# The query stages of three cross-attention layers rebuilt on 64-column tiles in a whole-decoder kernel

### What is the reference?

```python
# layer 0
q_hk = (hidden_q @ Wq.T).reshape(b, s, H, K)
q_big = jnp.einsum('bshk,hkq->bshq', q_hk, w_kc_q)
...
q_r = jnp.einsum('bshq,hqr->bhsr', q_big, W_qr)
k_r = jnp.einsum('bld,hdr->bhlr', kv_rope, W_kr)
scores = jnp.einsum('bhsr,bhlr->bhsl', q_r, k_r)
attn = jax.nn.softmax(scores, axis=-1)
ctx_c = jnp.einsum('bhsl,bld->bhsd', attn, kv_rope)
ctx_lat = jnp.einsum('bhsd,hkd->bshk', ctx_c, w_kc_kv)
out = ctx_lat.reshape(b, s, H * K) @ Wo.T
# layers 1 and 2: the same with, before q_r,
q_big = _apply_rope(q_big, sin_q[None, :, None, :], cos_q[None, :, None, :])
```

### What was edited?

- The second copy of q_hh is no longer a second set of 64 matmul columns: TensorE makes 64 columns, and ScalarE writes them twice (`high`), to both halves of the partitions.
- In the rotating stages the absorbed queries of token half n go to partitions 64 n to 64 n + 63 of one bank, in four float32 matmuls of 64 columns that alternate between the halves; q_rot has two buffers, w2 three, and the absorbed products of both halves stand together behind the next head's product.
- In the plain stage two heads share one product with x (128 columns = 2 x 64). W_qr W_kr is folded into w_kc_q first (`fold_in`, from a transposed copy of w_kc_q that is loaded as `kct`), and the result is combined with Wq (`combine`), each in 64 columns. Weights have four buffers, and merging, folding and combining run three, two and one head ahead.
- The rows W_kr are loaded and merged once, not twice, and the loops over heads are written out.

The core of the diff; lines taken out are left away here, the functions before stand above.

```diff
...
+    def got(self, row, bank):
+        return self.k.banks[DL * row:DL * (row + 1), bank, 0:NT].rearrange("p (b s) -> p b s", b=4)
+    def at(self, row, h, n):
+        return slice(DL * row, DL * (row + 1)), slice(4 * n, 4 * n + 4), slice(h * S, (h + 1) * S)
+    def high(self, act, h, n, row, bank, scale):
+        for to in (row, 1 - row):
+            act.activation(self.k.q_hh[self.at(to, h, n)], self.got(row, bank), ACT.Copy, scale=scale)\
+               .then_inc(self.sem["high"], 1)
+    def low(self, dve, t, h, n, row, bank, scale):
+        k = self.k
+        dve.wait_ge(self.sem["high"], 2 * t + 2)
+        dve.scalar_tensor_tensor(k.q_l[self.at(1, h, n)], self.got(row, bank), scale, k.q_hh[self.at(row, h, n)],
+                                 ALU.mult, ALU.subtract).then_inc(self.sem["low"], 1)
...
+        raw = q.sb("raw", [P, PLAIN_BUFFERS, D + DL + D])
+        kct = q.sb("kct", [CH, PLAIN_BUFFERS, 2, HK])
+        rkr = q.sb("rkr", [R, PLAIN_BUFFERS, CQ + DL])
+        w2 = q.sb("w2", [CH, 2, 2, DL])
+        fold = q.sb("fold", [HK, 2, DL])
+        w0_h, w0_l = q.sb("w0_h", [P, 2, DC, 2 * DL], F16), q.sb("w0_l", [P, 2, DC, 2 * DL], F16)
...
+        def product_of(s):
+            return ((s - 1) // 2, (s - 1) % 2) if 1 <= s <= H else None
+        def product_bank(p, n):
+            return 4 + 2 * (p % 2) + n
...
+                for h in range(PLAIN_BUFFERS, H):
+                    sp.wait_ge(sem["combined"], h - PLAIN_BUFFERS + 1)
+                    load(sp, h)
...
+                def merge(h):
+                    j = h % PLAIN_BUFFERS
+                    pe.wait_ge(sem[f"loaded{j}"], 48 * (h // PLAIN_BUFFERS + 1))
+                    if h >= 1:
+                        pe.wait_ge(sem["copied"], h)
+                    for c in range(2):
+                        pe.matmul(k.banks[0:CH, 1, c * DL:(c + 1) * DL], rkr[:, j, c * CH:(c + 1) * CH],
+                                  rkr[:, j, CQ:CQ + DL], start=True, stop=True)
+                    row = h % 2
+                    pe.matmul(k.banks[DL * row:DL * (row + 1), 2, 0:D], raw[:, j, D:D + DL], raw[:, j, D + DL:],
+                              start=True, stop=True).then_inc(sem["merged"], 1)
+                def fold_in(h):
+                    j = h % PLAIN_BUFFERS
+                    pe.wait_ge(sem["copied"], h + 1)
+                    if h >= 1:
+                        pe.wait_ge(sem["kept"], h)
+                    for c in range(2):
+                        ins = pe.matmul(k.banks[:, 0, 0:DL], kct[:, j, c, :], w2[:, h % 2, c, :], start=c == 0, stop=c == 1)
+                    ins.then_inc(sem["folded"], 1)
+                def combine(h):
+                    j = h % PLAIN_BUFFERS
+                    pe.wait_ge(sem["kept"], h + 1)
+                    if h >= 1:
+                        pe.wait_ge(sem["w_low"], h)
                     for c in range(DC):
...
+                        ins = pe.matmul(k.banks[:, 3, c * DL:(c + 1) * DL], raw[:, j, c * P:(c + 1) * P], fold[:, h % 2, :],
+                                        start=True, stop=True)
                     ins.then_inc(sem["combined"], 1)
...
+                def products(p, n):
+                    pe.wait_ge(sem["w_low"], 2 * p + 2)
+                    if p == 0:
+                        pe.wait_ge(sem["x_low"], n + 1)
+                    if p >= 2:
+                        pe.wait_ge(sem["low"], 4 * (p - 2) + 2 * n + 2)
+                    three_products(pe, k.banks[:, product_bank(p, n), 0:NT],
+                                   [w0_h[:, p % 2, c, :] for c in range(DC)], [w0_l[:, p % 2, c, :] for c in range(DC)],
+                                   [q.x_h[:, c, n * NT:(n + 1) * NT] for c in range(DC)],
+                                   [q.x_l[:, c, n * NT:(n + 1) * NT] for c in range(DC)]).then_inc(sem["big"], 1)
+                merge(0)
+                merge(1)
+                fold_in(0)
+                merge(2)
+                fold_in(1)
+                combine(0)
+                for s in range(H + 1):
+                    if s + 3 < H:
+                        merge(s + 3)
+                    if s + 2 < H:
+                        fold_in(s + 2)
+                    if s + 1 < H:
+                        combine(s + 1)
+                    if product_of(s):
+                        products(*product_of(s))
             @block.scalar
             def _(act):
...
+                def copy_merged(h):
+                    act.wait_ge(sem["merged"], h + 1)
+                    if h >= 2:
+                        act.wait_ge(sem["folded"], h - 1)
+                    act.copy(w2[:, h % 2, :, :], k.banks[0:CH, 1, 0:2 * DL].rearrange("p (c q) -> p c q", c=2))
+                    row = slice(DL * (h % 2), DL * (h % 2 + 1))
+                    act.copy(k.wvo[row, h // 2, :], k.banks[row, 2, 0:D]).then_inc(sem["copied"], 1)
+                def keep(h):
+                    act.wait_ge(sem["folded"], h + 1)
+                    if h >= 2:
+                        act.wait_ge(sem["combined"], h - 1)
+                    act.copy(fold[:, h % 2, :], k.banks[:, 0, 0:DL]).then_inc(sem["kept"], 1)
+                def high_w(h):
+                    p, j = h // 2, h % 2
+                    act.wait_ge(sem["combined"], h + 1)
+                    if p >= 2:
+                        act.wait_ge(sem["big"], 2 * (p - 2) + 2)
+                    act.activation(w0_h[:, p % 2, :, j * DL:(j + 1) * DL],
+                                   k.banks[:, 3, 0:DC * DL].rearrange("p (c q) -> p c q", c=DC), ACT.Copy,
                                    scale=W_SCALE).then_inc(sem["w_high"], 1)
...
+                def highs(p, n):
+                    act.wait_ge(sem["big"], 2 * p + n + 1)
+                    for row in range(2):
+                        q.high(act, 2 * p + row, n, row, product_bank(p, n), OUT_SCALE)
+                copy_merged(0)
+                copy_merged(1)
+                q.split_x_high(act, 0)
+                keep(0)
+                copy_merged(2)
+                q.split_x_high(act, 1)
+                keep(1)
+                high_w(0)
+                for s in range(H + 2):
+                    if product_of(s - 1):
+                        highs(*product_of(s - 1))
+                    if s + 3 < H:
+                        copy_merged(s + 3)
+                    if s + 2 < H:
+                        keep(s + 2)
+                    if s + 1 < H:
+                        high_w(s + 1)
             @block.vector
             def _(dve):
...
+                def low_w(h):
+                    p, j = h // 2, h % 2
+                    dve.wait_ge(sem["w_high"], h + 1)
+                    at = (slice(0, P), p % 2, slice(0, DC), slice(j * DL, (j + 1) * DL))
+                    dve.scalar_tensor_tensor(w0_l[at], k.banks[:, 3, 0:DC * DL].rearrange("p (c q) -> p c q", c=DC),
+                                             W_SCALE, w0_h[at], ALU.mult, ALU.subtract).then_inc(sem["w_low"], 1)
+                def lows(p, n):
+                    for row in range(2):
+                        q.low(dve, 4 * p + 2 * n + row, 2 * p + row, n, row, product_bank(p, n), OUT_SCALE)
                 dve.memset(k.q_hh[:, :, Q:], 0.0).then_inc(sem["padded"], 1)
...
+                q.split_x_low(dve, 0)
+                q.split_x_low(dve, 1)
+                low_w(0)
+                for s in range(H + 2):
+                    if product_of(s - 1):
+                        lows(*product_of(s - 1))
+                    if s + 1 < H:
+                        low_w(s + 1)
...
+        w2 = q.sb("w2", [CH, W2_BUFFERS, 2, DL])
+        q_rot = q.sb("q_rot", [CH, 2, 2, 2, NT])
...
+                def absorbed(h):
+                    pe.wait_ge(sem["rotated"], 2 * h + 2)
+                    pe.wait_ge(sem["copied"], h + 1)
+                    if h >= 1:
+                        pe.wait_ge(sem["low"], 2 * h)
                     for half in range(2):
+                        for n in range(2):
+                            ins = pe.matmul(k.banks[DL * n:DL * (n + 1), 7, 0:NT], w2[:, h % W2_BUFFERS, half, :],
+                                            q_rot[:, h % 2, n, half, :], start=half == 0, stop=half == 1)
                     ins.then_inc(sem["absorbed"], 1)
...
+                for h in range(H):
+                    if h + 1 < H:
+                        compressed(h + 1, 0)
+                    if h + 2 < H:
+                        merge(h + 2)
+                    if h + 1 < H:
+                        compressed(h + 1, 1)
+                    absorbed(h)
...
+                for h in range(H):
+                    if h + 2 < H:
+                        high_w(h + 2)
+                        copy_merged(h + 2)
+                    act.wait_ge(sem["absorbed"], h + 1)
                     for n in range(2):
+                        q.high(act, h, n, n, 7, 1.0)
...
+                        pool.wait_ge(sem["taken"], 2 * h + n + 1)
```

(223 more changed lines are left out.)

87 lines of the change are left out of this document (23 added, 64 removed).

### Where does the old version spend its time?

How to read it: one execution, slowest core, us unless ns; L and a number is a source line. 1 busy time by engine, 2 the same in 40 slices (tenths; PEclk the granted TensorE clock), 3 DMA queues, 4 the chain that set the end, 5 groups by cost and what they waited for, 6 DMA issues and landing times. The chain is left out here.

```text
span 2877.9 us, 40259 instructions
## 1 busy us (share of the span) xinstructions
PE 2458.1 (85%) x13670; PEld 1256.5 (44%) x13670; DVE 1738.6 (60%) x2665; ACT 1071.8 (37%) x1794; POOL 1393.1 (48%) x774
## 2 busy tenths in 40 slices
PE   2789899996998989799999598989799998573678
PEld 2445244443555556344444354556244443341344
DVE  5644666653666756666662566766666662459665
ACT  2344344442444422144444243422244443333343
POOL 4330699893000544299899000544398887014320
PEclk9979899997999989799999699989799999785779
DMA  2012000000221011000000121021000000201011
GB/s 66 16 47 60 1 1 1 1 1 32 61 60 52 6 53 56 0 1 1 1 1 1 43 61 47 1 62 46 0 1 1 1 1 1 66 29 19 17 32 47
DMA packets 68587, 71.37 MB, mean 25 GB/s; under 512 B 33878, under 2 KB 49842, under 8 KB 67990
## 3 DMA queue, kind: packets, MB, share of 16 engines
q1 hardware_dynamic: 68446, 69.52, 8.6%
HBM read 66.65 MB, written 2.69 MB: 24 GB/s over the span
## 5 line engine op out<-in xcount | busy, mean ns | idle before, releaser
L1111 POOL TENSOR_TENSOR L_xattn_total_w<-L_xattn_total_w,L_xattn_pr 128x800 f32<-128x800 f32 x432 | 812.9, 1882 | 99.5 <-ACT L_xattn_pr L1238 39.1
L1266 DVE TENSOR_REDUCE L_xattn_top<-banks 128x2 f32<-128x964 f32 (+1 forms) x420 | 477.4, 1137 | 357.2 <-PE banks L1124 352.5
L1238 ACT ACTIVATE L_xattn_pr<-banks 128x800 f32<-128x800 f32 x528 | 416.6, 835 | 584.7 <-PE banks L1160 584.6
L1171 PE MATMUL banks<-L_xattn_pr,kv_tok 128*64 128x400 f32 x2112 | 417.5, 513 | 0.0
L1157 PE MATMUL banks<-L_xattn_q_hh,kv_hl 128*128 128x400 f16 x1152 | 295.8, 338 | 0.0
L1160 PE MATMUL banks<-L_xattn_q_l,kv_h 128*128 128x400 f16 x1152 | 292.2, 335 | 0.0
L401 POOL MEMSET L_attn_v<- 100x4096 f32 x3 | 10.6, 3517 | 493.3 <-POOLq L120 493.3
L1124 PE MATMUL banks<-kv_hl,L_xattn_q_hh 64*128 64x482 f16 x498 | 196.4, 411 | 43.6 <-DVE L_xattn_top L1260 21.7
L1521 PE MATMUL banks<-L_ffn_src_h,L_ffn_gu_h 128*128 128x400 f16 x584 | 197.7, 339 | 14.4 <-DVE L_ffn_src_l L1670 14.4
L1289 DVE RECIPROCAL banks<-banks 128x100 f32<-128x100 f32 x192 | 134.8, 752 | 108.1 <-PE banks L1184 108.1
L1171 PEld LDWEIGHTS banks<-L_xattn_pr,kv_tok 128*64 128x64 f32 x2112 | 126.2, 136 | 167.6 <-issue 114.0
(11 more groups left out here) (261 smaller groups left out, 4528.9 us busy)
## 6 DMA issues: line engine op xcount, KB each, us to landing
L_ffn_gu<-in_L_ffn_gu SPq DMA_DIRECT2D x73, 256.0 KB, 2.7
L_xattn_raw<-in_L_xattn_raw SPq DMA_DIRECT2D x48, 384.0 KB, 3.1
L_ffn_dn<-in_L_ffn_dn SPq DMA_DIRECT2D x65, 128.0 KB, 2.0
L_xattn_rkr<-in_L_xattn_rkr SPq DMA_DIRECT2D x48, 80.0 KB, 3.0
ctx_raw<-in_ctx SPq DMA_DIRECT2D x8, 352.0 KB
L_attn_wo<-in_L_attn_wo SPq DMA_DIRECT2D x4, 256.0 KB, 4.4
L_ffn_expert_of<-in_L_ffn_expert_of SPq DMA_DIRECT2D x1, 1024.0 KB, 7.4
L_ffn_wd<-in_L_ffn_wd SPq DMA_DIRECT2D x1, 1024.0 KB, 4.7
```

What stands on the lines that cost most here:

```text
L1111: ins = pool.tensor_tensor(to, to, weights_of(u), ALU.add)
L1171: ins = pe.matmul(k.banks[DL * c:DL * (c + 1), 4, 0:NT], k.kv_tok[:, b, t, :], weights[:, c * NT:(c + 1) * NT], start=t == 0, stop=t == LT ...
L1238: act.activation(weights_of(u)[0:m, :].rearrange("p (c n) -> p c n", c=2), k.banks[0:m, bank:bank + 2, 0:NT], ACT.Exp).then_inc(sem["exped ...
L1266: dve.tensor_reduce(top3[:, 2 * p:2 * p + n], k.banks[:, 6:6 + n, 0:TOP], X, ALU.max)\
```

### How fast was the old version?

| | before |
|---|---|
| median of 3 executions | 2881.42 us (2881.01 to 2882.01) |
| profiled execution: time, span | 2879.75 us, 2877.9 us |
| granted TensorE clock, mean of the span | 0.91 |
| PE busy | 2458.1 us (85%) |
| DVE busy | 1738.6 us (60%) |
| POOL busy | 1393.1 us (48%) |
| ACT busy | 1071.8 us (37%) |

### Faster or slower?

Change in run time: -2.2%.

The changed kernel takes 2818.69 us (median of four executions, 2810.16 to 2824.16) against 2881.72 us before: a ratio of 0.978, 95% interval 0.9764 to 0.9795. The forecast was 2808 us, within 2785 to 2836.

A forecast was written before the change was run, and what follows sets the result against it. The prediction took TensorE to bound the query stages, ScalarE the plain one afterwards. From 2881.72 us, 45 us for rotated and 33 us for plain heads, sum 78 us, less some 5 us given back, led to 2808 us, range 2785 to 2836.

The forecast's parts named there:

- TensorE limits the query stages: In one plain and two rotating query stages, TensorE is the limit before the change: busy all 36.00 us at full clock.
- feared as the next limit: In rotated heads, VectorE needs at most 6.3 us, nearly TensorE's 6.9 to 7.3 us, so it takes back a little.
- Rotated heads: In the two rotating query stages, 8.6 us a head before; gain 1.4 us a head, 45 us over 32 heads.
- the 1.1 to 1.5 us that had been estimated: Absorbed queries of a rotated head fall from 3.1 us to 1.6 us by the rows, rather 2.7 to 1.6 at full clock.
- the narrower merges: In rotated heads on TensorE, narrower merges give another 0.2 us a head.
- Plain heads: In the plain query stage, a head falls from 5.1 to about 3.0 us, 33 us over 16 heads.
- 2.1 us of matmuls a head: In the plain stage, TensorE's matmuls take 2.1 us a head, with products halved and merging shrunk by the folding.
- let ScalarE set the step: In the plain stage, ScalarE limits: four copies of 0.51 us and four small ones, with handovers about 3.0 us a head.
- Plain stage as a whole: The plain query stage gains 2.1 us a head, 33 us over 16 heads.
- filling the pipeline in all stages: Across the query stages, a deeper pipeline to fill and unrolled code give back some 5 us.
- the gain of 73 us in the forecast: Over the three query stages, 78 us won, with some 5 us given back.
- The strongest way to slower: TensorE at 1.2 GHz in query stages: rotated heads nearly 14 us, 166 us more, kernel about 3035 us; slower had chance 0.03.

### Why the forecast held, and where its terms were off

**The main cause.** The kernel became faster by 63 us (2881.7 to 2818.7 us) because TensorE, which is the limit in the query stages before and after, has less to do for each head. In the rotating stages that is, above all, the absorbed queries: four float32 matmuls with 64 output columns, two for each half of the array's columns, run two at a time. Eight records took 1.49 us, where before eight records of 128 columns took 1.44 + 1.35 us. With the two halves pulled apart, so that twelve other matmuls stood between them, a group of four alone took its full time (0.39 us a record instead of 0.20) and the kernel took 2857.8 us, 39 us more than with them together. The two stages took 152.8 and 153.6 us before, 132.2 and 132.1 us with the halves together, and 150.8 and 153.1 us with them apart. So nearly all of their gain comes from running at the same time, and none is shown to come from narrower matmuls by themselves: records of 64 and of 128 columns start 0.336 us apart alike. Pulled apart, a head takes 8.86 us, 1.34 us more than the 7.52 us together, which is four starts of 0.336 us; in every second head it takes 8.43 us, because there another matmul of 64 columns, a merge, runs beside the group.

The two halves need not alternate: with the program order half 0, half 0, half 1, half 1 the eight still took 1.50 us and the kernel 2818.1 us. In the plain stage the product with x was shared by two heads (2.03 to 1.11 us a head) and the merging went from 3.13 to 1.99 us; changed alone, the plain stage gave 21 us.

The Trainium skill, TensorEngine Tiling, section "Key Properties", says that different tiles can carry out weight loads and matmuls in parallel. By that the halves run together, and the trace agrees: 0.20 us a record with both halves together, 0.39 us with them apart. The Trainium skill, TensorE: Matmul & The Clock Gate, section "The mechanism", says that matmuls start and end strictly in program order. By that the order half 0, 0, 1, 1 would let only neighbours overlap: two records of each matmul and four of each half, so seven starts of 0.336 us, 2.35 us. With that order the eight took 1.50 us; here the measurement decides. That each pair is one record of either half is inferred, from the 0.336 us that records of one half keep when they are alone.

**That TensorE limits the query stages** held. It was busy for all 36.00 us of a window in the rotating stage before and after, at full clock, and VectorE, feared as the next limit, waited for it (27.13 us busy of 36). In the new plain stage, from 190 to 246 us, it waited once, 0.85 us, for weights to be loaded.

**Rotated heads, forecast 1.4 us a head and 45 us in all.** The step went from 8.78 to 7.52 us, 1.26 us, and the two stages gave 42.1 us in the profiles. The step before was put at 8.6 us; 36 us over 4.1 heads are 8.8 us, as measured. The absorbed matmuls gave 1.30 us, inside the 1.1 to 1.5 us that had been estimated for them. The term that was mis-sized is the narrower merges: 0.2 us was forecast, 0.13 us came, and the products behind the mixed widths lost 0.17 us (4.06 to 4.23 us), a cost that was not in the sum. VectorE took nothing back.

**Plain heads, forecast 5.1 to 3.0 us a head.** The step went from 5.16 to 3.10 us, so the size was right, but the reason named for it was wrong, and the agreement is luck. The forecast estimated 2.1 us of matmuls a head and let ScalarE set the step. Moving ScalarE's second copies to VectorE took ScalarE from 7.34 to 5.15 us busy of 8, and the step stayed 3.10 us: TensorE sets it. The wrong term is the 2.1 us. Less 1.0 us for the halved product it leaves 1.1 us for the fourteen small float32 records, which is what their 1280 columns take at the pace of the long ones (400 columns in 0.336 us). They take 1.99 us: with weights of 128 columns, records start 0.112 us apart whether 64 or 128 columns stream, and where the shape of the weights changes, a further 0.05 to 0.1 us goes by. The Trainium skill, TensorE: Matmul & The Clock Gate, section "LDWEIGHTS (loading the stationary operand)", has a weight load last its columns over 1.2 GHz; an estimate by it is 0.107 us for 128 columns. The trace fits that: inside the groups of the folding and the combining, with weights of 128 columns, records start 0.112 us apart, though they stream only 64 columns. For the 96 columns of W_qr the estimate is 0.080 us, and those records start 0.085 us apart.

**Plain stage as a whole, forecast 33 us, less 5 us for filling the pipeline in all stages.** It gave 24.6 us in the profile (95.9 to 71.3 us). Sixteen steps are 82.6 us of the old stage and 49.6 us of the new, the 33 us of the forecast; all that comes beside the steps cost 13.3 us before and 21.7 us after. With the clock rising as early as before (21.5 us after the first merge, in the profile with 24 matmuls added ahead of the stage) the new stage took 68.0 us. By that subtraction, which no run shows by itself, about 5 us of the 8.4 us go to filling and emptying the deeper pipeline, as forecast, the wait of 0.85 us among them, and about 3 us to the clock, which rose 30 us after the first merge instead of 21 us. At 1.2 GHz a head takes 5.77 us instead of 3.10 us. So the gain of 73 us in the forecast was too large by 3 us for the rotated heads and by 3 us that the clock took, which the sum left out; that leaves the 66.7 us that the stages gave in the profiles. Between the medians it is 63 us, and the 4 us left are no more than the unchanged stretches and single executions differ by.

**The strongest way to slower, half clock in all query stages,** did not come in the rotating stages, where the granted clock was 1.00 in every window read of their middle. Their first 10 us ran at 0.50, as they had before (11 and 12 us), and over the whole stages the clock was 0.95, as it had been (0.95 and 0.94). In the plain stage it came in part: the clock stayed at 0.50 for 20 to 38 us after the first merge, and over six profiles of that stage its length went from 66.9 to 74.7 us with it. What makes the clock rise early or late is open; 24 wide matmuls in the idle time ahead did not change the kernel's median (2818.1 us).

### What carries over to other kernels?

Where output columns are computed twice only to have a second copy, halve them, and place the two 64-column tasks so that they can run at the same time: within a few instructions of each other, in different halves of the columns. The gain is there only if the partner is near; twelve matmuls of 96 columns between them lost nearly all of it. Price small float32 matmuls by their records in the trace (0.085 us with weights of 96 columns and 0.112 us with 128 here, and more where the shape changes), not by the columns that stream, before saying which engine will limit.

### What was not expected of the hardware?

- Matmuls of the two column halves ran in pairs even when the program listed all of one half first: eight records took 1.50 us so and 1.49 us alternating.
- The changed kernel's executions spread over 14 us, in the order of their mean granted clock: 2810.16 us at 0.910, 2815.14 at 0.907, 2822.24 at 0.905, 2824.16 at 0.904. Seven executions of before on one chip spread over 7 us (2876.81 us at 0.912 to 2883.82 at 0.908). Changes of less than that want several executions, and single profiles of one stage differ by as much as 8 us.
- The clock can differ ahead of the changed code as well: in the profile of after it fell at about 165.2 us, in the unchanged self-attention, and in that of before at about 172.7 us.
